# TensorE's order of work in two stages: the gate's product ahead of the next group's turning (RWKV), the output projection ahead of the product of b and c (scan)

### What is the reference?

```python
# RWKV channel mix, twice: x = x + 0.5 * mix(layernorm(x))
x_prev = jnp.concatenate([jnp.zeros((B, 1, C), x.dtype), x[:, :-1, :]], axis=1)
xr = mu_r * x + (1.0 - mu_r) * x_prev
xk = mu_k * x + (1.0 - mu_k) * x_prev
r = jax.nn.sigmoid(jnp.einsum('btc,dc->btd', xr, W_r))
k = jnp.einsum('btc,dc->btd', xk, W_k)
out = r * jnp.einsum('btc,dc->btd', jnp.square(jax.nn.relu(k)), W_v)
...
# the scan, per token (the kernel does it by chunks of 128 tokens)
Bx = jnp.einsum('bhp,bn->bhpn', x_t, B_t)
h = ae * h + dte * (le * Bx + (1.0 - le) * ae * prev_Bx)
y = jnp.einsum('bhpn,bn->bhp', h, C_t)
...
y = y_heads.reshape(*y_heads.shape[:-2], D_INNER) * jax.nn.silu(z)
y = y @ out_proj_w
```

### Which lines change?

In RWKV the call that turns group n+1 moves from ahead of the gate's product to behind it. In the scan `project(k)` moves from behind `products(k + 2, v)` to ahead of it. No instruction is added, removed or resized, and the other engines' programs stay as they are.

```diff
                     last.then_inc(pk_ready, 1)
-                    if coming:
-                        norm.turn(pe, ready, const, *coming)
                     wait_at(pe, prod_ready, n1, ready)
                     for t in range(GT):
                         for c in range(KC):
                             last = pe.matmul(pr[:, t, :], mixed[:, u, 0, c, t * P:(t + 1) * P], wr[:, c, :],
                                              start=(c == 0), stop=(c == KC - 1))
                     last.then_inc(pr_ready, 1)
+                    if coming:
+                        norm.turn(pe, ready, const, *coming)
                     wait_at(pe, act2_ready, n1, ready)
...
                         if more > 1:
                             turn(k + 2, v, (t + 2) % CH)
                             decays(k + 2, v, (t + 2) % CH, 0)
+                        project(k)
+                        if more > 1:
                             products(k + 2, v)
-                        project(k)
```

### What did one profiled run look like?

One profiled execution on the slowest core, in us unless ns is written; L12 is line 12 of the kernel. 1 busy time (PEld: TensorE's weight loads), 2 busy tenths in 40 slices (PEclk: granted clock), 3 DMA queues, 4 the chain that ended last, 5 costly groups with the idle time before them and its releaser, 6 DMA issues. The chain is left out here.

```text
span 2599.6 us, 50421 instructions
## 1 busy us (share of the span) xinstructions
PE 2126.9 (82%) x14924; PEld 1485.1 (57%) x14924; DVE 1589.6 (61%) x2541; ACT 1190.0 (46%) x1396; POOL 1157.1 (45%) x710
## 2 busy tenths in 40 slices
PE   4399967999769999999996459994879934999968
PEld 2299966777624444445444249994655513666646
DVE  8633335767558667866674943333765577666667
ACT  2022215666569767777681112221324424666622
POOL 1145435777758666766672124442011231444400
PEclk8599988999889999999998669997989965999989
DMA  7799934666665443443330759974201100100001
GB/s 238 297 291 304 266 73 147 192 202 187 192 120 94 81 81 73 89 83 77 66 74 17 284 180 301 303 210 97 65 22 57 57 16 25 33 28 28 25 29 49
DMA packets 513027, 328.37 MB, mean 126 GB/s; under 512 B 278816, under 2 KB 479904, under 8 KB 500256
## 3 DMA queue, kind: packets, MB, share of 16 engines
q1 hardware_dynamic: 494496, 301.95, 39.8%
q0 software_dynamic: 18432, 25.18, 5.0%
HBM read 230.60 MB, written 100.66 MB: 127 GB/s over the span
## 5 line engine op out<-in xcount | busy, mean ns | idle before, releaser
L1199 POOL TENSOR_TENSOR attn_total<-attn_total,attn_pr 128x1024 f32<-128x1024 f32 x128 | 308.0, 2406 | 156.6 <-ACT attn_pr L1221 148.0
L1216 ACT ACTIVATE attn_pr<-attn_pS 128x1024 f32<-128x1024 f32 x256 | 248.1, 1019 | 184.8 <-PE attn_pS L1243 184.1
L1257 PE MATMUL attn_pO<-attn_pr,attn_vs 128*64 128x512 f32 x1024 | 250.4, 609 | 14.1 <-DVE attn_raw L1126 6.9
L1221 ACT ACTIVATE attn_pr<-attn_pr 128x2048 f32<-128x2048 f32 x128 | 244.9, 1914 | 9.8
L892 POOL TENSOR_TENSOR heads_rn<-heads_ss,const_minus_half 128x16 f32<-128x16 f32 x64 | 208.2, 3266 | 77.2 <-DVE heads_ss L848 76.9
L654 PE MATMUL moe_b_pH<-moe_b_xgT,moe_b_w 128*128 128x128 f32 x1536 | 186.1, 280 | 0.0
L654 PE MATMUL moe_a_pH<-moe_a_xgT,moe_a_w 128*128 128x128 f32 x1536 | 185.0, 279 | 0.0
L654 PEld LDWEIGHTS moe_b_pH<-moe_b_xgT,moe_b_w 128*128 128x128 f32 x1536 | 177.4, 194 | 7.9 <-issue 7.9
L1195 POOL TENSOR_TENSOR attn_total<-attn_pr 128x1024 f32<-128x1024 f32 x64 | 153.9, 2405 | 61.6 <-ACT attn_pr L1221 61.3
L654 PEld LDWEIGHTS moe_a_pH<-moe_a_xgT,moe_a_w 128*128 128x128 f32 x1536 | 176.2, 193 | 7.9 <-issue 7.9
L961 PE MATMUL heads_pc<-heads_w,heads_xT 128*128 128x512 f32 x384 | 152.9, 398 | 9.3 <-DVE heads_xT_lo L841 9.3
(11 more groups left out here) (433 smaller groups left out, 4777.4 us busy)
## 6 DMA issues: line engine op xcount, KB each, us to landing
moe_a_w<-in_w SPq DMA_DIRECT2D x48, 1024.0 KB, 6.1
qkv<-heads_qkv SPq DMA_DIRECT2D x96, 512.0 KB, 3.3
moe_b_w<-in_w SPq DMA_DIRECT2D x48, 1024.0 KB, 6.2
attn_qk<-qkv SPq DMA_DIRECT2D x256, 128.0 KB, 3.1
attn_vs<-qkv SPq DMA_DIRECT2D x64, 256.0 KB, 2.9
moe_a_w<-in_w SPq DMA_DIRECT2D x48, 256.0 KB, 8.8
moe_b_w<-in_w SPq DMA_DIRECT2D x48, 256.0 KB, 8.6
all_x<-x SPq DMA_DIRECT2D x16, 512.0 KB, 6.3
```

The source lines that it names most:

```text
L1199: pool.tensor_tensor(total[:, p], total[:, p], pr[:, b, :, j, :], ALU.add).then_inc(added, 1)
L1216: act.activation(pr[:, p % 2, :, j, :], pS[:, j % 2], ACT.Tanh).then_inc(tanh_ready, 1)
L1221: act.activation(keys, keys, ACT.Exp, scale=CLAMP * DH ** -0.5).then_inc(exp_ready, 1)
L1257: last = pe.matmul(pO[rows, :], vs[:, p % 4, j, rows], pr[:, p % 2, v, j, :], start=(j == 0), stop=(j == GT - 1))
```

### How long did it take before?

| | before |
|---|---|
| median of 3 runs (lowest, highest) | 2605.01 us (2596.65, 2608.81) |
| the profiled execution: its time, its span | 2601.28 us, 2599.6 us |
| mean granted clock of TensorE | 0.912 |
| TensorE busy | 2126.9 us (82%) |
| VectorE busy | 1589.6 us (61%) |
| ScalarE busy | 1190.0 us (46%) |
| first to last `step_back` of `rwkv_a` (8 groups) | 1815.2 to 1912.7 us |

### What was predicted before the run?

The prediction took VectorE to set the pace in RWKV and TensorE, nearly always at work, in the scan. It summed 2605 + 43 (two RWKV stages) - 10 (scan) = 2638 us, with a range of 2623 to 2656 us.

### Did it help?

Slower: a run takes 1.6% more time than it did.

The change made the kernel slower: 2647.07 us (median of 4 runs, 2640.24 to 2652.6) against 2606.91 us (median of 4 runs, 2596.65 to 2610.13). The ratio is 1.0162, with a 95% interval of 1.0135 to 1.019.

The account below looks back on a forecast made before the run.

Parts of the forecast that it names:

- The sum: Whole kernel: 2605 us before, plus 43 us for the two RWKV stages, minus 10 us for the scan, giving 2638 us.
- TensorE's clock: RWKV: TensorE would idle more, and a lower clock could make the kernel slower than forecast; no size given.
- the scan's gain: Scan: the projection fills TensorE's 11.0 us wait for the copies of b and c; 10 us gained.
- the order: RWKV: gate's product ahead of the transposes delays the step back 3.5 us; 21.5 us per stage, 43 us for two.
- VectorE's later masked product: Scan: the masked product of b and c comes later, at no cost, as VectorE idles 33.5 us before the residual addition.

### Why was the prediction right?

The sum said 2638 us, the median was 2647.07 us, and the direction and the main cause were right. The main cause is the place of the gate's product in RWKV: both RWKV stages together got 67.2 us longer (39.8 us in `rwkv_a`, 27.4 us in `rwkv_b`), and the scan gave 15.7 us back. But TensorE's clock was left out of the sum and the scan's gain was put too low, two misses in opposite directions.

**The main cause: the gate's product can't fill the gap into which it was moved, and it delays the transposes that VectorE needs next.** It waits for the previous group's output, which comes at the end of VectorE's round, so it starts when it did before, and the turning of the next group's rows, ScalarE's copy of them and VectorE's first read of that copy (the step back) queue up behind it. The forecast was 3.5 us for each group, 43 us for the two stages. Where the gate's product kept its 3.69 us, the group takes 16.13 us in `rwkv_b` in place of 12.56: 3.57 us, and VectorE's new wait is 3.48 us. In `rwkv_a`, where it took 6.52 us, the group takes 20.30 us in place of 13.89; less the product's extra 2.83 us that is 3.58 us again. The run that shows it moved that wait: with both reorderings in, but the product waiting only for the gate that reads its buffer, the kernel took 2592.9 us against 2603.8 us, and of the 67.2 us that the two RWKV stages lost only 8.8 us were left. With that wait gone TensorE's pause ahead of the product went too, so this run takes away the order's cost and the clock's together. With RWKV's reordering alone the kernel took 2666.72 us, 62.9 us more than before.

**The clock was the step that failed: it was named as a risk (the product is now on the path) but put at nothing in the sum.** With the new order TensorE idles 3.66 us ahead of the gate's product in `rwkv_a` and 2.33 us in `rwkv_b`, and the granted clock was read at 0.50, the 1.2 GHz of its two levels, under a gate's product of each stage. By their lengths it was low under six of the eight gate's products of `rwkv_a`, all but the first and the last, and under three of `rwkv_b`, every second one. The six of `rwkv_a` take 6.34, 6.52, 6.61, 6.66, 6.69 and 6.76 us in place of 3.69, which is 17.4 us in all; the three of `rwkv_b` take 5.38, 5.38 and 5.41 us, 5.1 us more. So 22.5 us of the 67.2 us are put down to the clock, and the other 44.7 us to the order, close to the 43 us of the forecast. The split is read from the rows of one execution. The Trainium skill, "TensorE: Matmul & The Clock Gate", section "HAM oscillation — how this bites in real kernels", describes a loop that waits in each round, lets the clock drop and pays for it in each round anew. The trace agrees, with a granted clock of 0.50 read under one gate's product of `rwkv_a` and much the same length, 6.34 to 6.76 us, in all six steady groups; in `rwkv_b` only every second group paid. The kernel before had two such slow products in `rwkv_a` (5.38 us, at 1868.71 and 1896.47 us), and the step back behind them still came every 13.9 us, since they stood off the path, behind the turning: the reordering put the clock's cost where VectorE waits for it. That the length is the clock and not the engines beside it was shown by filling the idle time, with both reorderings in, with transposes that nothing reads: in `rwkv_a` the product went back to 3.69 us at a granted clock of 1.00, and a steady group of `rwkv_a` from about 20.3 to 17.47 us. The kernel gained less, 2639.13 us against 2647.07 us, as in `rwkv_b` the product with W_k became slow instead (5.37 us in place of 3.67).

**One stage was read for both.** The forecast took one group of `rwkv_b` for the two stages. In `rwkv_a` VectorE also adds a second input in each group (1.22 us), so TensorE idles longer ahead of the gate's product, 3.66 us against 2.33 us. The clock costs 17.4 us there against 5.1 us; that the longer pause is the whole reason is not shown.

**The scan's gain was mis-sized.** The forecast was 10 us, from the 11.0 us that TensorE waited ahead of the product of b and c. The scan's trace is 15.7 us shorter, and with that swap alone the kernel took 2584.81 us against 2603.8 us. From start to start a chunk went from 8.90 to 8.37 us; TensorE idled 2.32 us in 50 us before, about 0.41 us in each chunk, and not at all after. The rest of the 0.53 us shows only as matmuls that follow each other more closely: 696 in place of 654 in the 50 us, 6% more in 5% more busy time. Why they do is not shown. The claim that VectorE's later masked product costs nothing held: VectorE's wait only moved to it.

The terms missed by +24 us (the clock 22.5, the order 1.7) and by -6 us (the scan), so with the terms at their measured sizes the sum would have been 2607 + 67 - 16 = 2658 us, just above the range of 2623 to 2656 us. That the median came within 9 us of the forecast is therefore in part luck. It is 11 us below the 2658. Of these, 5.7 us lie ahead of `rwkv_a`, where the two profiled executions differ by this much for reasons that no run here isolates, and the profiled execution of before, at 2601.28 us, was itself 5.6 us below its median.

### What carries over to other kernels?

Before moving work into an engine's gap, look at what the work itself waits for: if it is released by the same event that ends the gap, it fills nothing, and what now stands behind it is late. Ask too whether the wait is the buffer's true one; here the product needed only the gate that reads its buffer, and with that wait the RWKV stages lost 8.8 us in place of 67. Here pauses of 2.3 and 3.7 us in each group went with half of TensorE's clock for the product behind them, in some groups or in all, so price what follows a pause at both levels once it is on the path.

### What did the runs show of the hardware that was not expected?

- The low clock isn't tied to one gap. With 3.66 us of idle time ahead of each gate's product, the first of them took 3.69 us, the next 5.38, the later ones 6.64 to 6.76 us (RWKV's reordering alone); with both reorderings it was 6.34 us the first time already. With 2.33 us it was 3.69 and 5.38 us by turns. With one long pause in each steady group, of 2.11 us (`rwkv_a` with the product's wait moved), every product kept its 3.6 to 3.7 us, and with pauses of 2.4 us in the kernel before two of eight gate's products were slow.
- Filling one gap in a round sent the low clock to the product behind another: in `rwkv_b` W_k's product went from 3.67 to 5.37 us in five groups running while the gate's product stayed at 3.62 us, and the stage gained 0.3 us.
